# Gated cross-attention with a routed expert layer: keys padded by transfers, quads of scores, eight experts by halves of the tokens

### What is the reference?

```python
# x [8,256,128], ctx [8,512,128], 16 heads of 8, mask all true in these inputs
def xattn(Q, K, V, mask):
    q = (Q @ Wq.T + bq).reshape(B, Nq, H, D)        # H = 16, D = 8
    k = (K @ Wk.T + bk).reshape(B, Nk, H, D)
    v = (V @ Wv.T + bv).reshape(B, Nk, H, D)
    scores = einsum('bqhd,bkhd->bhqk', q, k) / sqrt(D)
    attn = softmax(where(mask[:, None], scores, -inf), axis=-1)
    return einsum('bhqk,bkhd->bqhd', attn, v).reshape(B, Nq, E) @ Wo.T + bo

def ffn(h):                                         # 2048 tokens, 16 experts, top 4
    probs = softmax(h @ router_w + router_b)
    topw, topi = top_k(probs, 4); topw /= topw.sum(-1)
    c = one_hot_sum(topi, topw)                     # [tokens, 16]
    return sum(c[:, e] * (gelu(h @ w1[e] + b1[e]) @ w2[e] + b2[e]) for e in range(16))

x = x + tanh(g_xattn) * xattn(layernorm(x), ctx, ctx, mask)
x = x + tanh(g_ffn) * ffn(layernorm(x))
```

### What was edited?

Everything is unrolled, and there is one branch, on whether the masks of all batches keep everything; in the kept case no mask is added anywhere. Split keys and queries are written to DRAM and read back by transfers straight into padded keys (five buffers of four heads) and stacked queries. The scores for the maxima are four products of 32 rows into four banks, reduced by one instruction of VectorE over 128 x 4 x 512. A unit of transposed scores is one head and two key tiles, in a ring of three banks, which the small tasks (projections, transposes) share. Maxima are negated, transposed and added to the queries for two groups at once. Layer normalisation and most splits move to GpSimd; routing is cut into six parts, those of the first half between the blocks of the batch before the last. Eight experts go by halves of the tokens, and the split weights have eight slots.

```diff
+EARLY_E = 8
+TURNS = [(e, half) for half in range(2) for e in range(EARLY_E)] + [(e, half) for e in range(EARLY_E, NEXP) for half in range(2)]
+UNITS_E = len(TURNS) * MT
 AHEAD = 3
+WBUFS, WSLOTS = 4, 8
+CWBUFS = 4
+PARTS = 6
 SCALE = float(D) ** -0.5
 EPS = 1e-5
 MASKED = 1e30
-LN_STEPS = 2 * QT + 2 + 9
...
+        def passing(b, kk):
+
+            for_act = {0: ("xn_t", b + 2), 1: ("k", b + 2), 2: ("q", b + 2), 3: ("attn_t", b - 1), 4: ("x1_t", b - 2),
+                       7: ("v", b + 1)}
+            for_dve = {1: ("heads_t0", b - 1), 2: ("heads_t1", b - 1), 3: ("max_t", 2 * b + 1), 5: ("wo", b - 1),
+                       6: ("logits", b - 2), 7: ("max_t", 2 * b + 2)}
+            if b == 0:
+                for_act = {1: ("k", 2), 5: ("xn_t", 2), 6: ("q", 2), 7: ("v", 1)}
+            if b == B - 1:
+                for_act[7] = ("x1_t", B - 2)
+            found = []
+            for task, at in (for_act.get(kk, ("", -1)), for_dve.get(kk, ("", -1))):
+                found.append((task, at) if 0 <= at < (HALVES if task == "max_t" else B) else None)
+            return found
+
+
+        ORDER = [("max_t", 0)]
+        for k in range(B * BLOCKS):
+            for_act, for_dve = passing(k // BLOCKS, k % BLOCKS)
+            ORDER += [("unit", HG * k), ("unit", HG * k + 1), for_dve, ("unit", HG * k + 2), ("unit", HG * k + 3), for_act]
+        ORDER = [item for item in ORDER if item]
...
+            def keys_to_scratch(b):
+                kd = k_rows[b % 2]
+                sp.wait_ge(khi_ok, b + 1)
+                sp.wait_ge(klo_ok, b + 1)
+                for at, half in ((0, k_hi), (1, k_lo), (2, k_hi)):
+                    sp.dma_start(kd[:, 8 + 8 * at:16 + 8 * at, :].rearrange("h d n -> h (d n)"),
+                                 half[:, :].bitcast(F32)).then_inc(st_k, 16)
+
+            def queries_to_scratch(b):
+                qd = q_rows[b % 2]
+                sp.wait_ge(qhi_ok, b + 1)
+                sp.wait_ge(qlo_ok, b + 1)
+                if b >= 2:
+                    sp.wait_ge(ld_q[b % 2], 64 * (b // 2))
+                for at, half in ((0, q_hi), (1, q_hi), (2, q_lo)):
+                    sp.dma_start(qd[:, 8 + 8 * at:16 + 8 * at, :].rearrange("h d n -> h (d n)"),
+                                 half[:, :].bitcast(F32)).then_inc(st_q, 16)
+
+            def pad_keys(n):
+
+                b, g, s = n // G, n % G, n % KBUFS
+                if n < KBUFS:
+                    sp.wait_ge(k_zero[s], 1)
+                else:
+                    sp.wait_ge(st_full, (n - KBUFS + 1) * 8)
+                if g == 0 or b < 2:
+                    sp.wait_ge(st_k, 48 * (b + 1))
+                for i in range(HG):
+                    sp.dma_start(k_pad[s][R * i:R * (i + 1), i, :].bitcast(F32), k_rows[b % 2][HG * i + g, :, :]).then_inc(
+                        ld_k[s], 16)
+
+            def stack_queries(b):
+                sp.wait_ge(st_q, 48 * (b + 1))
+                if b >= 2:
+                    sp.wait_ge(qshift_ok, 2 * (b - 2) + 2)
+                for i in range(HG):
+                    src = q_rows[b % 2][HG * i:HG * (i + 1), :, :].rearrange("g r n -> r g n")
+                    sp.dma_start(q_stack[R * i:R * (i + 1), b % 2, :, :].bitcast(F32), src).then_inc(ld_q[b % 2], 16)
+
...
-            def pad(b, p, g):
-                if g == 0:
-                    pool.wait_ge(maskq_ok, b + 1)
-                wait_apart(pool, ks_ok, b * G + g + 1)
-                if isinstance(b, int) and b < 2:
-                    pool.wait_ge(zeroed[p], g + 1)
-                for i in range(HG):
-                    last = pool.tensor_scalar(k_pad[R * i:R * (i + 1), p, HG * g + i, :], k_stack[R * i:R * (i + 1), g % 2, :],
-                                              1.0, 0.0, ALU.mult, ALU.add)
-                last.then_inc(pad_ok, 1)
...
+            def weight_halves(e):
+                pool.wait_ge(ld_exp[e % 2], 16 * (e // 2 + 1))
+                high, low = halves[e % WSLOTS]
+                if e >= WSLOTS:
+                    pool.wait_ge(ff_done, last_unit(e - WSLOTS))
+                elif e >= WBUFS:
+                    pool.wait_ge(st_full, B * UNITS - (16 if e < WBUFS + 2 else 8))
+                pool.tensor_scalar(high, w_raw[:, e % 2, :], 1.0, 0.0, ALU.mult, ALU.add).then_inc(w_hi_ok, 1)
+                pool.wait_ge(w_hi_ok, e + 1)
+                pool.tensor_tensor(low, w_raw[:, e % 2, :], high.bitcast(F32), ALU.subtract).then_inc(w_lo_ok, 1)
+
+            def k_halves(b):
+                pool.wait_ge(k_ok, b - 1)
+                pool.wait_ge(st_k, 48 * b)
+                pool.tensor_copy(k_hi[:, :], k_all[:, :]).then_inc(khi_ok, 1)
+                pool.wait_ge(khi_ok, b + 1)
+                pool.tensor_tensor(k_lo[:, :], k_all[:, :], k_hi[:, :].bitcast(F32), ALU.subtract).then_inc(klo_ok, 1)
+
+            def q_halves(b):
...
-            def exp(b, g, j):
-                kt, pair = j // 2, j % 2
-                act.wait_ge(st_full, b * 32 + g * 8 + j + 1)
-                if pair == 0:
-                    wait(act, pv_done, b * 16 + g * 4 - 3 + kt)
-                act.activation(probs[:, kt, pair * CH:(pair + 1) * CH], st[j % 2], ACT.Exp, scale=SCALE).then_inc(exp_done, 1)
-
...
+            def exp(u):
+
+                j = u % 8
+                act.wait_ge(st_full, u + 1)
+                if j % 4 == 0:
+                    wait(act, pv_done, 2 * (u // HG) - 2)
+                kt, i = 2 * (j // 4), j % 4
+                act.activation(probs[:, kt:kt + 2, i, :], bank_of("unit", u).rearrange("p (k q) -> p k q", k=2), ACT.Exp,
+                               scale=SCALE).then_inc(exp_done, 1)
+
+            def heads_copy(n):
...
+
+            act.wait_ge(ld_mask, 16)
+            act.wait_ge(minus_ok, 1)
+            act.activation(probs[:, 0:2, :, :].rearrange("p k i q -> p (k i q)").bitcast(BF16), mask_all, ACT.Identity,
+                           bias=minus_kept[:, :], accum_out=mask_sum[:, :]).then_inc(sum_ok, 1)
+            k_hi_half(1)
...
-            def row_max(b, p, g, k):
-                qt, i = k // HG, k % HG
-                if g == 0 and k == 0:
-                    dve.wait_ge(maskq_ok, b + 1)
-                wait_apart(dve, sc_full, b * 32 + (g * 8 + k + 1))
-                h = HG * g + i
-                dve.tensor_tensor_reduce(sc[k % SC], sc[k % SC], maskq[:, p, qt, :], 1.0, -3.0e38, ALU.add, ALU.max,
-                                         maxes[:, p, qt, h:h + 1]).then_inc(max_done, 1)
-
-            def minus_max(b, p, g):
...
+            def row_max(s):
+
+                b, g, qt = s // BLOCKS, s % BLOCKS // 2, s % 2
+                if s % BLOCKS == 0 and b >= 2:
+                    dve.wait_ge(xbo_ok, b - 1)
+                dve.wait_ge(sc_full, s + 1)
+                dve.tensor_reduce(maxes[:, b % 2, qt, g, :], sc, AX_X, ALU.max).then_inc(max_done, 1)
...
+            for k in range(B * BLOCKS):
+                b, kk = k // BLOCKS, k % BLOCKS
+                n = k + LEAD - 1
+                if n < B * BLOCKS:
+                    row_max(n)
+                    if n % 4 == 3:
+                        minus_max(n // 4)
+                task, at = passing(b, kk)[1] or ("", 0)
+                if task.startswith("heads_t"):
+                    normalise(at, int(task[-1]))
+                if task == "max_t":
+                    shift(at)
+                if task == "wo":
+                    residual(at)
+                    x1_statistics(at, 0)
+                    if b == B - 1:
+                        for step in range(1, 4):
+                            x1_statistics(at, step)
+                if task == "logits":
+                    logits_out(at)
+                if 0 < b < B - 1 and kk == 5:
+                    x1_statistics(b - 1, 1)
+                    x1_statistics(b - 1, 2)
+                if 0 < b < B - 1 and kk == 6:
+                    x1_statistics(b - 1, 3)
+                if b == 0 and kk == 1:
+                    dve.wait_ge(ld_x, 16)
+                    x_statistics(slice(2 * QT, TT), 4 * QT + 11)
+                if b == B - 2 and kk != 1 and kk < PARTS + 1:
+                    router(0, max(kk - 1, 0))
+                if b == B - 1 and kk == 6:
+                    weights_out(0, [banks[:, 2, :], banks[:, 3, :]])
+
+            def weigh(v):
+                dve.wait_ge(ld_cw[v // MT % CWBUFS], 16 * (v // MT // CWBUFS + 1))
                 dve.wait_ge(gelu_ok, v + 1)
-                if not (isinstance(v, int) and v < 2):
+                if v >= 2:
...
+            def next_bank(task, b):
+
+                n = place[task, b]
+                if n >= 3:
+                    pe.wait_ge(*taken(*ORDER[n - 3]))
+                return st[n % 3]
+
...
-            def stack_k(b, g):
-                bank = misc_bank(f"k_stack{g}", b)
-                pe.wait_ge(klo_ok, b + 2)
-                pe.matmul(bank, sel[:, 2, g, :], k_hi[:, :], start=True, stop=False)
```

(194 more changed lines are left out.)

1230 lines of the change are left out of this document (489 added, 741 removed), and 3 rows, old and new, of the table MISC.

### What did one profiled run look like?

One profiled execution on the slowest core, in us unless ns is written; L12 is line 12 of the kernel. 1 busy time (PEld: TensorE's weight loads), 2 busy tenths in 40 slices (PEclk: granted clock), 3 DMA queues, 4 the chain that ended last, 5 costly groups with the idle time before them and its releaser, 6 DMA issues.

```text
span 599.5 us, 10826 instructions
## 1 busy us (share of the span) xinstructions
PE 511.7 (85%) x3082; PEld 345.9 (58%) x3082; DVE 462.8 (77%) x1078; ACT 364.8 (61%) x547; POOL 179.3 (30%) x237
## 2 busy tenths in 40 slices
PE   4799799798499799499799599777999899998996
PEld 2465465465266365256466355455877677776774
DVE  7779688588378678468778578589799878888787
ACT  3666477376267467266467457364777677776773
POOL 6705306306204406304504601341031222232220
PEclk9789899899899999889989889798999999999999
DMA  8210010010010010000000100052332233222301
GB/s 232 69 36 2 3 36 2 3 36 2 5 36 2 3 36 2 5 18 2 2 2 2 38 2 2 10 172 88 99 119 87 89 130 133 87 87 87 126 32 70
DMA packets 16704, 29.87 MB, mean 50 GB/s; under 512 B 5712, under 2 KB 10208, under 8 KB 14976
## 3 DMA queue, kind: packets, MB, share of 16 engines
q1 hardware_dynamic: 15680, 28.61, 14.7%
q10 hardware_dynamic: 960, 0.40, 0.4%
HBM read 27.83 MB, written 1.18 MB: 48 GB/s over the span
## 4 chain that ended last, share of the span: by engine, by line
PE 67%; DVE 11%; issue 11%; POOL 6%; ACT 2%; DMA 2%; DVEq 0%; POOLq 0%; ACTq 0%
PE banks L1055 11%; PE banks L1186 11%; PE banks L1070 11%; PE banks L1041 9%; PE banks L1173 4%; PE banks L1175 4%; PE banks L1174 4%; POOL k_pad L399 4%; POOL k_pad L397 2%; PE banks L949 2%; PE banks L1026 2%; PE banks L970 2%; DVE banks L671 2%; DVE probs L858 2%; PE banks L977 2%
## 5 line engine op out<-in xcount | busy, mean ns | idle before, releaser
L671 DVE CUSTOM_DVE_ANT_0 banks<-banks,maskq 128x512 f32<-128x512 f32 x256 | 175.1, 706 | 88.2 <-PE banks L1041 85.4
L467 ACT ACTIVATE probs<-banks 128x512 f32<-128x512 f32 x256 | 150.2, 600 | 133.0 <-PE banks L1055 131.5
L1055 PE MATMUL banks<-q_shift,k_pad 128*128 128x256 f32 x512 | 126.4, 330 | 33.9 <-issue 33.2
L360 POOL TENSOR_SCALAR k_pad<-k_stack 32x512 fp32r<-32x512 f32 x128 | 79.1, 618 | 198.9 <-ACT k_stack L447 188.0
L1055 PEld LDWEIGHTS banks<-q_shift,k_pad 128*128 128x128 f32 x512 | 86.4, 197 | 78.5 <-issue 50.9
L858 DVE TENSOR_TENSOR probs<-probs,v_one 128x1024 f32<-128x1024 f32 x64 | 92.1, 1442 | 23.8 <-ACT probs L564 18.9
L1041 PE MATMUL banks<-k_pad,q_stack 128*128 128x512 f32 x256 | 105.8, 418 | 2.9 <-DVE maxes L671 2.4
L1186 PE MATMUL banks<-k_pad 128*128 128x512 f32 x384 | 99.7, 396 | 4.3 <-DVE k_pad L862 2.8
L564 ACT ACTIVATE probs<-banks,b 128x1024 f32<-128x1024 f32 x64 | 71.5, 1119 | 39.6 <-PE banks L1175 34.2
L1070 PE MATMUL banks<-probs,v_one 128*32 128x256 f32 x1024 | 84.5, 403 | 2.8 <-issue 2.8
L1186 PEld LDWEIGHTS banks<-k_pad 128*128 128x128 f32 x384 | 72.0, 189 | 22.7 <-DVE k_pad L862 4.1
(11 more groups left out here) (124 smaller groups left out, 537.1 us busy)
## 6 DMA issues: line engine op xcount, KB each, us to landing
v_one<-expert_weights SPq DMA_DIRECT2D x12, 1024.0 KB, 4.7
w_raw<-in_experts SPq DMA_DIRECT2D x16, 256.0 KB, 4.7
v_one<-expert_weights SPq DMA_DIRECT2D x8, 512.0 KB, 5.2
ctx_t<-in_ctx_t SPq DMA_DIRECT2D x8, 256.0 KB, 3.2
probs<-in_sel SPq DMA_DIRECT2D x1, 1024.0 KB, 8.3
maskq_u<-in_maskq SPq DMA_DIRECT2D x8, 128.0 KB, 2.2
maskt_u<-in_maskt SPq DMA_DIRECT2D x8, 128.0 KB, 2.7
out<-x_t SPq DMA_DIRECT2D x4, 256.0 KB, 2.6
```

The source lines that it names most:

```text
L360: last = pool.tensor_scalar(k_pad[R * i:R * (i + 1), p, HG * g + i, :], k_stack[R * i:R * (i + 1), g % 2, :], 1.0, 0.0, ALU.mult, ALU.add)
L467: act.activation(probs[:, kt, pair * CH:(pair + 1) * CH], st[j % 2], ACT.Exp, scale=SCALE).then_inc(exp_done, 1)
L671: dve.tensor_tensor_reduce(sc[k % SC], sc[k % SC], maskq[:, p, qt, :], 1.0, -3.0e38, ALU.add, ALU.max, maxes[:, p, qt, h:h + 1]).then_inc( ...
L1055: last = pe.matmul(st[j % 2][:, s * NQ:(s + 1) * NQ], k_pad[:, p, HG * g + 2 * pair + s, kt * P:(kt + 1) * P], q_shift[:, g % 2, :], start ...
```

### What were the times without the change?

| | |
|---|---|
| time, median of 3 | 595.75 us (595.15 to 596.88) |
| span of the profiled execution | 599.5 us |
| TensorE busy | 511.7 us, 85% |
| VectorE busy | 462.8 us, 77% |
| ScalarE busy | 364.8 us, 61% |
| GpSimd busy | 179.3 us, 30% |
| chain that ended last | PE 67%, DVE 11%, issue 11%, POOL 6%, ACT 2%, DMA 2% |

### Did it help?

The edit saved 16.6% of the run time.

The kernel takes 495.51 us (median of 4 runs, 494.16 to 496.7) against 595.45 us of the kernel before: the ratio is 0.8338, with an interval of 0.8288 to 0.8388. The profiled execution has a span of 492.2 us, and its stages are read from that; that of the kernel before spans 599.5 us, about 4 us above its median, so the two spans differ by 107 us and the medians by 100.

A forecast was written before the change was run, and what follows sets the result against it. It took VectorE's loop, with hand-over to and from TensorE, to set attention's block. Start 37 + attention 256 + changeover 8 + expert units 178 + tail 6 = 485 us, plus 5 for slower first blocks: 490 us, range 455 to 530.

The forecast's parts named there:

- The branch pause: In attention, at each batch's start: a pause listed among the things removed, with no size given.
- VectorE and ScalarE idle on TensorE, which waits for their banks: In attention before the change: no engine is full; VectorE and ScalarE idle mostly on TensorE, which waits for their banks.
- VectorE's loop sets the block: In attention: reduction 2.3 us, tasks 0.7 us and hand-over about 0.9 us make a block 3.9 to 4.1 us.
- The old maxima: In attention: 256 masked maxima at 706 + 142 ns; one reduction over four cuts 27 us a batch to about 19 us.
- Attention 256 us, start 37 us: Attention: 32 us a batch, 256 us for eight; units start at 37 us instead of 29.68 us, behind five quads.
- 8 us of changeover: Between attention and the steady experts: 8 us, as the routing path mostly leaves the end.
- 178 us of units: In the experts: twelve products of 0.23 us make a unit of 2.78 us, 64 units 178 us.
- 6 us of tail: At the end of the kernel, after the experts' units: 6 us.
- The splits of weights were ready ahead: In the experts: weight splits are ready ahead; no separate size given.
- another 5 us added for slow first blocks: On top of the summed stages: 5 us for first blocks that run slower, from 485 to 490 us.
- The strongest way to the other side: In attention: 32-row products don't overlap, bank waits add up; block 5.7 us, kernel 600 us; chance of slower 0.04.

### Why was the prediction right in the total, and where its terms missed?

The forecast was 490 us (455 to 530); the kernel took 495.51 us.

**The main cause.** The change makes the kernel faster by 100 us, and attention alone shrank by 103 us between the two traces (transposed scores from 345 to 242 us). Half of that is control flow. With only the per-batch branch and the batch loops taken out of attention in the kernel before, it took 548.92 us, 50 us less; with the branch put back at each batch the changed kernel lost 27 us by the ratios, 35 us by the medians. In the kernel before TensorE stood 36 us in ten pauses, 31.9 us of them in seven ahead of a batch: 7.6 and 7.9 us where the loop jumps back, 2.7 to 4.5 us elsewhere. Behind a pause of 2.8 us its granted clock was 0.66 for 5 us, and over most of attention it was 0.94, against 0.99 without branches and loops, about 16 us more. The Trainium skill (Runtime: NRT & Kernel Launch, Instruction fetch mechanics) says that a taken branch to code outside the prefetched window has to fetch it first. By that, pauses belong at taken branches and nowhere in straight code, and the traces agree: eight pauses of over 2 us with the branches and loops, none without. Each of the seven ahead of a batch also holds a packet or more on a DMA queue that the profile calls instruction; with the branch put back in the changed kernel these packets lie beside the pauses, so that a fetch fills them isn't shown.

The other half is less time in each block of four units. The kernel before without its branches took 4.60 us a block of attention, the changed one 3.79 us. Two parts of TensorE's saving were put back one at a time: by the medians, quads over 128 rows in place of four side-by-side strips of 32 cost 27 us, and the stacking products' columns cost 23 us. VectorE's four maxima in place of one reduction cost 21 us. By the ratios to the kernel before these are 23, 24 and 18 us, and in attention alone 23, 20 and 16 us. The three overlap (with 50 us they would make more than 100), so they are prices of undoing each alone, not shares; what each is worth together with the others stays open.

**Point by point.**

- *The branch pause was named as removed, without a price.* It is worth about half of the gain: with the loops, whose jumps the forecast didn't name, 50 us. The forecast got its attention stage from engine durations, so its sum needed no price, but it left out why the old stage was so far above them.
- *VectorE and ScalarE idle on TensorE, which waits for their banks.* The first half was right, the second holds for the smaller part. In attention before, TensorE's score products waited 2.4 us for a maximum and the weight loads of its transposed scores 22 us for an exponential, against 36 us in pauses for which the profile shows no releaser.
- *VectorE's loop sets the block: about 2.3 us of reduction, 0.7 us of tasks, 0.9 us of hand-over, 3.9 to 4.1 us.* The reduction took 2.29 us and the block 3.79 us, so the forecast was 3 to 8 per cent high. What sets the block is not VectorE alone. Work put into the stretch where quad and reduction alternate over one buffer showed nearly whole when it was TensorE's (0.31 of 0.35 us a block), and to two thirds when it was VectorE's (16 of 26 us in attention). That VectorE's part showed while TensorE's busy time stayed at 226 us (223 in the changed kernel) fits the alternation. Columns put into the units instead, which cost TensorE about 0.14 us a block, 9 us in all (read from one block of the timeline), lengthened attention by 5.4 us, but at a granted clock of 0.99 in place of 0.97, worth about 4 us, so they don't tell. TensorE was also busy for 223 of 243 us of attention, and whether the alternation or TensorE's total would bind first stays open.
- *The old maxima cost 706 + 142 ns each, 27 us a batch.* Wrong reading. Run four in a row in the changed kernel, they came every 0.65 us, because the 142 ns run beside the next one: four take 2.69 us. The reduction saves 0.40 us a block, not 1.1.
- *Attention 256 us, start 37 us.* Measured 242 and 38.0 us.
- *Experts: 8 us of changeover, 178 us of units, 6 us of tail, 192 us.* Measured 212 us from the last transposed score to the end. The unit was right (2.79 us in the steady stretch, 2.78 forecast). The miss is the changeover: it was sized at 8 us, yet the stretch from 281.5 to 340 us, 58 us, held only 74 output products, some twelve units' worth, and twelve at the steady pace take 34 us: about 24 us where 8 had been put. The routing of the second half runs on VectorE between units there (5.5 us of steps from 317.9 to 335.3 us), but how the 24 us divide isn't shown; moving GpSimd's small steps of the last batch to VectorE changed nothing (496.12 us). The splits of weights were ready ahead, as forecast: TensorE waited 11.2 us for them in the kernel before and not at all now. Later every second split of VectorE takes nearly twice its time beside GpSimd's splitting of weights, as the next view shows.

The timeline of the changed kernel in the second half of the early experts, with VectorE's and GpSimd's splits and TensorE's weight loads for the output products (start, us, engine, line, operation):

```profile
385.91 1.22 PEld L1145 LDWEIGHTS banks<-k_pad 128*128 128x128 f32 x6 [0.86 <-DVE k_pad L900]
...
387.14 1.22 DVE L900 TENSOR_TENSOR k_pad<-probs,k_pad 128x1024 fp32r<-128x1024 f32 x1
...
388.92 2.14 POOL L469 TENSOR_TENSOR k_pad<-w_raw,k_pad 128x512 fp32r<-128x512 f32 x1
389.83 2.31 DVE L900 TENSOR_TENSOR k_pad<-probs,k_pad 128x1024 fp32r<-128x1024 f32 x1
392.20 1.22 PEld L1145 LDWEIGHTS banks<-k_pad 128*128 128x128 f32 x6 [0.89 <-DVE k_pad L900]
```

The same split takes 1.22 us alone and 2.31 us beside GpSimd's, whose own takes 2.14 us where it took 1.27 to 1.29 us between 286.9 and 315.7 us; TensorE waits for it, and two units come every 6.29 us (385.91 to 392.20) in place of 5.58. Over the seven pairs from 360 to 404 us that is 5 us. The Trainium skill (SBUF — State Buffer, SBUF: two separate sides) says that VectorE and GpSimd share one pair of ports as an exclusive lock, also when VectorE reads two SBUF tensors while GpSimd reads SBUF; the two lengthened operations here do that, and the trace agrees: neither runs at its pace until the other has ended.

That the total came within 1 per cent is luck: the terms missed in opposite ways, attention 14 us too high, with another 5 us added for slow first blocks, and the experts 20 us too low.

- *The strongest way to the other side: the four 32-row products don't overlap, and a block takes 5.7 us.* They overlap: a quad takes 0.51 us, its four products one behind another 0.92 us at the pitch of 0.23 us. Without the overlap the kernel took 522.76 us, so this alone could never have made it slower than before. That independent row tiles can run in parallel is also what the Trainium skill states (TensorEngine Tiling (Array Packing), Key Properties).

### What carries over to other kernels?

When a stage takes far longer than the busy time of each of its engines, look for waits marked "issue" with no releaser before costing any instruction: pauses of some microseconds at loop or branch boundaries, and a lower clock behind them, were worth as much here as all the work removed. A loop's jump back can cost more than twice a branch (7.6 and 7.9 against 2.7 to 3.2 us here), so it is the first to unroll. Read the pitch of a repeated instruction from the timeline; a sum of mean durations counts twice what overlaps. Before reading a difference of some microseconds, compare the granted clocks: 0.97 and 0.99 over attention were 4 us here. A wait taken from one engine to another isn't gone until the time says so, as the small steps moved from GpSimd to VectorE showed.

### What was not expected of the hardware?

The loss behind a pause: after 2.8 us without work TensorE's granted clock was 0.66 over 5.0 us, so a pause cost about 1.7 us more than its length. GpSimd was held off as well as holding off: twelve operations on 128x2 took 1.0 to 1.3 us each beside VectorE's splits and weightings, and 0.20 to 0.23 us in attention. And columns can cost less than expected: 384 extra columns of bf16 ahead of fp32r products of 256 columns lengthened the stretch by 0.07 us, where 768 columns of fp32r in the quad's bank showed 0.31 us a block. That the bf16 columns ran while the weights of the next products were loaded would explain it and isn't shown.
